# Attention scores contracted over 64 partitions, two units at a time in two row tiles of TensorE

## What was changed

The stack holds 8 heads in partitions 0 to 63 and 8 heads in partitions 64 to 127, in half the free dimension, and there is one for each batch. A score matmul contracts over 62 or 64 partitions of one half. `both` issues a maxima unit and a transposed unit that lie in opposite halves matmul by matmul in turns; 33 of the 48 units of each kind go through it, 11 groups of heads with three parts each. The parts of a maxima unit are taken in another order. The casts of the identity and of the mask go from VectorE to ScalarE, the stack memsets are halved in size and divided anew between VectorE and GpSimd, two of the loads change places, and the order of calls on all engines is written anew (in the diff only a piece of TensorE's is shown).

```diff
-ROWS_HI, ROWS_MID, ROWS_LO = 0, 64, 33
-ROW_STEP = 4
-ROW_MAX = 126
+HROWS = 64
+ROWS_HI, ROWS_MID, ROWS_LO = 0, 5, 2
+ROW_STEP = 8
+ROW_MAX = 62
 NSTACK = 3
 EW = 2 * D
 NPE = E // 2
-WARM = 0
...
+A_PARTS = (1, 2, 0)
...
-        qk_st = ring("qk_st", 3, [P, H, 2, T], F32R)
+        qk_st = ring("qk_st", NB, [P, HH, 2, T], F32R)
...
+                k = b % 2
+                if b < 2:
+                    sp.wait_ge(q_st_set.sem, q_st_set.at(b))
                 else:
-                    sp.wait_ge(b_ready.sem, b_ready.at(b - 3))
+                    sp.wait_ge(q_late_set.sem, q_late_set.at(b - 2))
+                sp.wait_ge(k_st_set.sem, k_st_set.at(b))
                 sp.wait_ge(hi_ready.sem, hi_ready.at(b))
...
-                rows = [qk_st[i][row:row + ROW_STEP * (HD - 1) + 1:ROW_STEP, :, :, :].rearrange("d h n t -> d (h n t)").bitcast(F32)
+                rows = [qk_st[b][row:P:ROW_STEP, :, :, :].rearrange("d h n t -> d (h n t)").bitcast(F32)
                         for row in (ROWS_HI, ROWS_MID, ROWS_LO)]
...
-                    sp.dma_start(q_st[b % 3][ROW_MAX + r:ROW_MAX + r + 1, hf * HH:(hf + 1) * HH, :].bitcast(F32),
+                    sp.dma_start(q_st[b][ROW_MAX + r:P:HROWS, hf * G:(hf + 1) * G, :].bitcast(F32),
                                  m_hl[hf][:, r, :].bitcast(F32)).then_inc(m_landed[hf].sem, 16)
...
             section(1)
+            inputs(1)
             inputs(0)
+            section(3)
             section(2)
...
+            def a_score(b, c, k, g):
+
+                n, bank_ = A_PARTS[k], query_bank(b, PARTS * c + k)
+                rows = slice(HROWS * (c % 2), HROWS * (c % 2) + ROW_MAX)
                 if n == 0:
-                    mm(bank_[:, :], ident_b[:, :], above_b[:, :], start=True, stop=False)
+                    h = G * (c // 2) + g
+                    return mm(bank_[:, g * P:(g + 1) * P], q_st[b][rows, h, 0:P],
+                              k_st[b][rows, h, 0:P], start=False, stop=g == G - 1)
+                h = G * (c // 2) + 2 * n - 2 + g
+                return mm(bank_[:, g * T:(g + 1) * T], q_st[b][rows, h, P:T],
+                          k_st[b][rows, h, :], start=g == 0, stop=False)
+
+            def a_mask(b, c, k):
+
+                bank_ = query_bank(b, PARTS * c + k)
+                if A_PARTS[k] == 0:
+                    return mm(bank_[:, :], ident_b[:, :], above_b[:, :], start=True, stop=False)
+                own = bank_[:, :].rearrange("p (g t x) -> p g t x", g=2, t=NT)[:, :, 1, :]
+                return mm(own, ident_b[:, :], above_b[:, 0:2 * P].rearrange("p (g x) -> p g x", g=2),
+                          start=False, stop=True)
...
+            def a_unit(b, c, k):
+
+                a_waits(b, PARTS * c + k)
+                if A_PARTS[k] == 0:
+                    a_mask(b, c, k)
                     for g in range(G):
-                        h = G * c + g
-                        last = mm(bank_[:, g * P:(g + 1) * P], q_st[i][0:ROW_MAX, h, 0:P],
-                                  k_st[i][0:ROW_MAX, h, 0:P], start=False, stop=g == G - 1)
+                        last = a_score(b, c, k, g)
                 else:
-                    for g in (2 * n - 2, 2 * n - 1):
-                        h = G * c + g
-                        mm(bank_[:, (g % 2) * T:(g % 2 + 1) * T], q_st[i][0:ROW_MAX, h, P:T],
-                           k_st[i][0:ROW_MAX, h, :], start=g % 2 == 0, stop=False)
-                    own = bank_[:, :].rearrange("p (g t x) -> p g t x", g=2, t=NT)[:, :, 1, :]
-                    last = mm(own, ident_b[:, :], above_b[:, 0:2 * P].rearrange("p (g x) -> p g x", g=2),
-                              start=False, stop=True)
+                    for g in range(2):
+                        a_score(b, c, k, g)
+                    last = a_mask(b, c, k)
                 last.then_inc(a_ready.sem, 1)
...
+            def b_score(b, c, n, g):
+
+                bank_ = SB[(PARTS * c + n) % 2]
+                rows = slice(HROWS * (c % 2), HROWS * (c % 2 + 1))
                 if n < 2:
-                    for g in (2 * n, 2 * n + 1):
-                        h = G * c + g
-                        last = mm(bank_[:, (g % 2) * T:(g % 2 + 1) * T], k_st[i][:, h, 0:P],
-                                  q_st[i][:, h, :], start=True, stop=True)
-                else:
-                    for g in range(G):
-                        h = G * c + g
-                        last = mm(bank_[:, g * P:(g + 1) * P], k_st[i][:, h, P:T],
-                                  q_st[i][:, h, P:T], start=True, stop=True)
+                    h = G * (c // 2) + 2 * n + g
+                    return mm(bank_[:, g * T:(g + 1) * T], k_st[b][rows, h, 0:P],
+                              q_st[b][rows, h, :], start=True, stop=True)
+                h = G * (c // 2) + g
+                return mm(bank_[:, g * P:(g + 1) * P], k_st[b][rows, h, P:T],
+                          q_st[b][rows, h, P:T], start=True, stop=True)
+
+            def b_unit(b, c, n):
+
+                b_waits(b, PARTS * c + n)
+                for g in range(2 if n < 2 else G):
+                    last = b_score(b, c, n, g)
                 last.then_inc(b_ready.sem, 1)
...
+            def both(ab, ac, bb, bc, k):
+
+                a_waits(ab, PARTS * ac + k)
+                b_waits(bb, PARTS * bc + k)
+                if A_PARTS[k] == 0:
+                    a_mask(ab, ac, k)
+                for g in range(2 if k < 2 else G):
+                    a_last = a_score(ab, ac, k, g)
+                    b_last = b_score(bb, bc, k, g)
+                b_last.then_inc(b_ready.sem, 1)
+                if A_PARTS[k] != 0:
+                    a_last = a_mask(ab, ac, k)
+                a_last.then_inc(a_ready.sem, 1)
...
-            a_unit(1, 1, 0)
-            b_unit(0, 0, 0)
-            b_unit(0, 0, 1)
             inputs(2)
-            a_unit(1, 1, 1)
-            a_unit(1, 1, 2)
-            b_unit(0, 0, 2)
+            both(1, 1, 0, 0, 0)
+            both(1, 1, 0, 0, 1)
             queries_keys(2)
-            b_unit(0, 1, 0)
-            a_unit(1, 2, 0)
-            b_unit(0, 1, 1)
-            a_unit(1, 2, 1)
-            b_unit(0, 1, 2)
+            both(1, 1, 0, 0, 2)
+            both(1, 2, 0, 1, 0)
+            both(1, 2, 0, 1, 1)
+            both(1, 2, 0, 1, 2)
             weighted(0, 0)
...
+            def mask():
+                act.wait_ge(loaded[1].sem, loaded[1].at(0))
+                run(ident_b[:, :], ident, ACT.Copy)
+                act.wait_ge(loaded[2].sem, loaded[2].at(0))
+                run(above_b[:, :].rearrange("p (g x) -> p g x", g=G),
+                    cut["above"].unsqueeze(1).to_broadcast([P, G, P]), ACT.Copy).then_inc(above_set.sem, 1)
...
-                vec.memset(above_b[:, :], 0.0).then_inc(warm_set.sem, 1)
                 vec.memset(ones_r[:, :].bitcast(F32), 1.0).then_inc(consts_set.sem, 1)
                 vec.memset(eb_st[:, :].bitcast(F32), 0.0).then_inc(bias_zeroed.sem, 1)
-                vec.memset(q_st[0][:, :, :].bitcast(F32), 0.0).then_inc(q_st_set.sem, 1)
-
-            def mask():
-                dve.wait_ge(loaded[1].sem, loaded[1].at(0))
-                vec.tensor_copy(ident_b[:, :], ident)
-                dve.wait_ge(loaded[2].sem, loaded[2].at(0))
-                dve.wait_ge(p2qk_ready.sem, p2qk_ready.at(0))
-                vec.tensor_copy(above_b[:, :].rearrange("p (g x) -> p g x", g=G),
-                                cut["above"].unsqueeze(1).to_broadcast([P, G, P])).then_inc(above_set.sem, 1)
+                for i in range(2):
+                    vec.memset(q_st[i][:, :, :].bitcast(F32), 0.0).then_inc(q_st_set.sem, 1)
...
-                c, n = SLOTS[slot]
+                c, k = SLOTS[slot]
+                n = A_PARTS[k]
...
             key_constants(0)
             key_constants(1)
-            query_constants(1)
+            key_constants(2)
+            query_constants(2)
+            key_constants(3)
+            query_constants(3)
             value_constants()
-            key_constants(2)
...
-        return a.reshape((H, HD) + a.shape[1:]).swapaxes(0, 1).reshape(a.shape)
+
+        return a.reshape((2, 2, G, HD) + a.shape[1:]).transpose(
+            (1, 3, 0, 2) + tuple(range(4, 3 + a.ndim))).reshape(a.shape)
```

More of the change, by code:

```diff
@@ L457, in _ @@
             mm = nc.tensor.matmul
[L459 to L462, removed]
             def first_warm(n):
@@ L809, in _ @@
+            both(2, 0, 0, 3, 2)
+            both(2, 1, 1, 0, 0)
+            queries_keys(3)
+            both(2, 1, 1, 0, 1)
+            both(2, 1, 1, 0, 2)
             weighted(0, 3)
[L810 to L813, removed]
+            both(2, 2, 1, 1, 0)
+            both(2, 2, 1, 1, 1)
+            values(3)
             by_token(0, 0)
-            inputs(3)
             by_token(0, 1)
-            a_unit(2, 2, 0)
@@ L833, in _ @@
-            b_unit(1, 3, 0)
-            a_unit(2, 3, 2)
+            both(2, 3, 1, 2, 1)
```

(179 more changed lines are left out.)

156 lines of the change are left out of this document (53 added, 103 removed).

## The computation

```python
x = layernorm(x + linear_attention(x))
q_in = rope(x)
q, k, v = q_in @ Wq.T + bq, q_in @ Wk.T + bk, x @ Wv.T + bv        # 16 heads of 8
scores = einsum('bqhd,bkhd->bhqk', q, k) / sqrt(8)
attn = softmax(where(causal, scores, -inf))
x1 = layernorm(x + (attn @ v) @ Wo.T + bo) * w1 + b1
top_gates, top_idx = top_k(softmax(x1 @ gate_w.T + gate_b), 2)
moe = sum(select(x1 @ expert_w.T + expert_b, top_idx) * top_gates)
x = layernorm(layernorm(x1 + moe) * w2 + b2 + x)
```

## The kernel as it stood

| | before |
|---|---|
| median of 3 runs | 151.43 us (151.36 to 151.49) |
| the profiled execution | 151.26 us |
| span of its slowest core | 149.7 us (cores: 143.6 to 149.7) |
| TensorE busy | 115.0 us, 77% of the span |
| TensorE weight loads (PEld) | 92.4 us, 62% |
| VectorE | 104.6 us, 70% |
| ScalarE | 63.2 us, 42% |
| GpSimd | 83.7 us, 56% |
| shares in the chain of waits | TensorE 48%, VectorE 18%, DMA 13%, issue 11% |

### Profiler output for the unedited kernel

One profiled execution on the slowest core, in us unless ns is written; L12 is line 12 of the kernel. 1 busy time (PEld: TensorE's weight loads), 2 busy tenths in 40 slices (PEclk: granted clock), 3 DMA queues, 4 the chain that ended last, 5 costly groups with the idle time before them and its releaser, 6 DMA issues.

```text
span 149.7 us, 3458 instructions; the slowest of 8 cores (143.6 to 149.7 us)
## 1 busy us (share of the span) xinstructions
PE 115.0 (77%) x953; PEld 92.4 (62%) x953; DVE 104.6 (70%) x319; ACT 63.2 (42%) x147; POOL 83.7 (56%) x112
## 2 busy tenths in 40 slices
PE   0596555983998998899979999999987948986000
PEld 0355322662787885689858888889875937576000
DVE  4928978461989976394886585986794578467971
ACT  3072002327020776355753755728596243314010
POOL 7999822617900886308386234585588774436051
PEclk9999997799699999999999999999999995599755
DMA  3994000043230015000240000000000001000002
GB/s 92 225 316 177 8 0 2 4 109 114 70 128 4 13 31 180 8 7 0 67 152 0 4 4 0 11 2 0 4 4 0 0 7 37 0 0 15 25 0 72
DMA packets 5941, 7.09 MB, mean 47 GB/s; under 512 B 417, under 2 KB 4769, under 8 KB 5922
## 3 DMA queue, kind: packets, MB, share of 16 engines
q1 hardware_dynamic: 5778, 6.77, 15.3%
q10 hardware_dynamic: 144, 0.10, 0.4%
HBM read 3.07 MB, written 0.52 MB: 24 GB/s over the span
## 4 chain that ended last, share of the span: by engine, by line
PE 48%; DVE 18%; DMA 13%; issue 11%; POOL 2%; ACT 2%; SPq 1%; DVEq 1%; POOLq 1%; ACTq 0%
DMA qk_st<-hl 11%; PE bank L731 6%; PE bank L603 4%; PE bank L662 4%; PE bank L598 3%; DVE mx L1337 3%; PE bank L646 3%; DMA pack<-params 3%; PE bank L641 3%; PE bank L595 2%; PE bank L484 2%; PE bank L703 2%; DVE x_in L1448 2%; PE bank L729 2%; PE bank L565 2%
## 5 line engine op out<-in xcount | busy, mean ns | idle before, releaser
L1337 DVE TENSOR_REDUCE mx<-bank 128x2 f32<-128x512 f32 (+1 forms) x48 | 31.2, 680 | 8.4 <-PE bank L598 5.0
L1009 ACT ACTIVATE shared<-bank 128x512 f32<-128x512 f32 x48 | 27.5, 594 | 17.2 <-PE bank L641 9.1
L1771 POOL TENSOR_SCALAR_AFFINE_SELECT shared<-shared 128x1024 f32<-128x1024 f32 x16 | 17.5, 1092 | 16.4 <-ACT shared L1009 16.4
L1752 POOL TENSOR_SCALAR ve<-mv 128x2 f32<-128x2 f32 x16 | 3.5, 217 | 29.5 <-DVE mv L1260 29.4
L731 PE MATMUL bank<-w_hl,x_hl 128*128 128x256 f32 x96 | 17.0, 297 | 0.0
L603 PE MATMUL bank<-qk_st 126*128 126x256 f32 x64 | 14.9, 320 | 0.1
L731 PEld LDWEIGHTS bank<-w_hl,x_hl 128*128 128x128 f32 x96 | 14.9, 206 | 0.0
L641 PE MATMUL bank<-qk_st 128*128 128x256 f32 x64 | 14.5, 316 | 0.0
L1754 POOL TENSOR_TENSOR rs<-ve,half_neg 128x2 f32<-128x2 f32 x16 | 11.5, 717 | 2.4
L598 PE MATMUL bank<-qk_st 126*128 126x128 f32 x64 | 12.5, 320 | 0.0
L662 PE MATMUL bank<-shared,v_aug 128*32 128x256 f32 x128 | 10.5, 391 | 0.5 <-POOL shared L1771 0.5
(11 more groups left out here) (145 smaller groups left out, 262.9 us busy)
## 6 DMA issues: line engine op xcount, KB each, us to landing
qk_st<-hl SPq DMA_DIRECT2D x12, 256.0 KB
pack<-params SPq DMA_DIRECT2D x1, 780.0 KB, 12.1
pack<-params SPq DMA_DIRECT2D x1, 705.0 KB, 10.4
shared<-xt SPq DMA_DIRECT2D x2, 256.0 KB, 3.8
x_in<-x SPq DMA_DIRECT2D x2, 256.0 KB, 9.7
out<-u_lin SPq DMA_DIRECT2D x4, 128.0 KB, 1.8
pack<-params SPq DMA_DIRECT2D x1, 385.0 KB, 6.2
qk_st<-m_hl SPq DMA_DIRECT2D x16, 8.0 KB
```

Source lines behind the costliest of these rows:

```text
L1009: run(dst, src, ACT.Exp, scale=SCALE).then_inc(b_used.sem, 1)
L1337: vec.tensor_reduce(dst, query_bank(b, slot)[:, :].rearrange("p (g x) -> p g x", g=heads), AX.X, ALU.max).then_inc(a_used.sem, 1)
L1771: gp.affine_select(out=blocks, in_=blocks, compare_op=ALU.is_ge, fill=0.0, base=0, pattern=[[0, 2 * G], [1, P]], channel_multiplier=-1).th ...
```

## Timing with the edit

Run time went down by 1.2%.

The changed kernel takes 149.74 us (median of 20 runs, 148.84 to 151.46), against 151.71 us of the kernel before in 20 runs beside it: the ratio is 0.9883, with a 95% interval of 0.9849 to 0.9917, so it is 1.2% or about 1.8 us faster. The forecast was 147.0 us, 2.9% faster.

A forecast was written before the change was run, and what follows sets the result against it. The prediction took TensorE to set the pace from the first score units to the last paired one. From 151.4 us it took 4.8 + 0.5 - 0.9 = 4.4 us, giving 147.0 us, range 142.5 to 151.5.

The forecast's parts named there:

- TensorE as the bound there: From the first score units to the last paired one, TensorE sets the pace: busy all 18 us between 79 and 97 us.
- The work itself stays: In the 33 pairs of score units, columns, masks, reductions and exponentials stay the same; with full overlap the transposed part vanishes.
- a ceiling of 9.7 us: Score units on TensorE: fully overlapped halves save 0.88 us for each of 11 head groups, 9.7 us at most.
- half, 4.8 us: Paired score units: half the ceiling, 4.8 us, since weight loads may not overlap and pairs wait for two free banks.
- coarser turns: On TensorE, transposes and experts wait behind pairs, which gives back about 0.9 us.
- The moved casts and memsets: At the start, moved casts and halved memsets save about 0.5 us; the first stack transfer still waits for the projection chain.
- The transfers: Stack transfers, 5.35 us in the chain, move the same bytes into twice as many partitions: counted as nothing.
- The way to the other side: In the 33 pairs, halves hardly overlap and each pair adds about 0.1 us of wait: 154.7 us; chance of slower 0.17.

## Review

### Why the time fell by less than forecast, and from another place

The change made the kernel 1.2% faster (ratio 0.9883, interval 0.9849 to 0.9917); forecast were 147.0 us, 2.9% faster. The main cause of the measured gain is the start, not the row tiles: in the kernel before, VectorE's casts of the identity and the mask, ahead of the first denominators, were held by a 3.5 us memset on GpSimd on five or six of the eight cores, and took up to 3.8 us in place of 0.23 us. The change took these casts to ScalarE and ended the stack's memsets ahead of them. On the kernel before, moving only the casts measured a ratio of 0.983 (0.975 to 0.9909), and moving only that one memset to where GpSimd idles 0.9815 (0.9747 to 0.9883). The row tiles gave nothing net: with every score matmul at full height and all else changed, the stage from the first to the last score unit took 79.3 us against 79.6 us, and the kernel 148.21 us against 149.74 us, a difference that lies mostly ahead of that stage and behind it.

- **What bounds the score stage.** The prediction took TensorE as the bound there, from the first score unit to the last paired one. That holds where units are paired: between 79 and 97 us of the changed kernel TensorE is busy for 16.67 of 18 us, VectorE for 13.22 and ScalarE for 10.72.
- **"The work itself stays" was the step that failed.** It counted the same columns and masks, let the transposed unit of each of 33 pairs vanish for a ceiling of 9.7 us, and took half, 4.8 us. The overlap is there, better than assumed: the partner in the other half adds 3 ns, weight load and all, and 22 pairs of two matmuls and 11 of four, at 0.117 and 0.111 us each, hide 22 x 0.234 + 11 x 0.444 = 10.0 us. But the mask and all other work stay at full height, and each change of shape costs, 0.19 us into half height and 0.09 us out of it, for which the sum had no term. On one core the trace has 41 entries from full height and 42 exits: 41 x 0.19 + 42 x 0.09 = 11.6 us. Of these, 6.3 us fall between the first transposed and the last maxima unit, and there the row tiles do gain: 43.4 us against 45.4 us at full height. The other 5.3 us are paid by the units that stand alone, 15 of each kind, which hide nothing. Where 4.8 us were expected off the score stage, the row tiles left it as it was (79.6 us against 79.3 us at full height), and with the new order it grew from 76.7 to 79.6 us.
- The Trainium skill's page "TensorEngine Tiling (Array Packing)", section "Key Properties", says that tiles load weights and multiply in parallel, and that changing the tiling mode drains TensorE. The trace agrees with both: 3 ns for the partner, 0.19 and 0.09 us for the changes.
- **The clock was not in the sum.** With row tiles all eight cores ran partly at the lower level between 42 and 54 us (mean granted clock of 0.52 to 0.75 in the first half of that stretch); with full-height scores in the same order, in the new stack and in the old one, all eight had 1.00 there. The core with 3.4 us at that level in its score stage took 78.0 us for it, those with 6.8 us 79.6 us, those with 10.2 us 80.6 us; without the loss it would be 76 to 77 us by these points (an estimate), so about half of the 4.8 us was there and the clock took it back. Ahead of that fall, from 36 to 42 us, TensorE was busy for 5.64 to 6.00 of 6 us on seven of the eight cores (5.10 on the other), with full-height scores for 4.75 to 5.30. Why row tiles bring the clock down there was not taken apart.
- **The new order has a price too.** With the new order, the old stack and every score matmul at full height the score stage was 78.5 us, against 76.7 us before, and against 75.1 to 75.2 us on the three cores of before that kept the full clock in it: the last batch's maxima come some 7 us sooner, and its transposed units then stand for 22 us with no maxima unit beside them (12.9 us before). The prediction booked 0.9 us for coarser turns; the order cost at least 1.8 us.
- **The moved casts and memsets were mis-sized.** The prediction gave them 0.5 us, since the first stack transfer still waits for the same projections. That chain does stay, but the projections wait for the denominators, and those waited for the held casts: the first maxima unit moved from 36.45 to 33.35 us, 3.1 us. With the casts alone moved on the kernel before it came at 33.7 us.
- The Trainium skill's page "SBUF — State Buffer", section "Who interferes with whom", says that VectorE's casts can enter a mode that uses the ports it shares with GpSimd, and that whichever engine comes first keeps them for its whole instruction while the other blocks. The trace agrees: the cast that started at 14.51 us, behind a memset of 14.47 us, took 3.55 us; the one at 14.03 us, ahead of it, 0.23 us.
- **The transfers were booked as nothing.** They fell from over 5 us in the chain to a median of 3.3 us, with the same bytes in twice as many partitions. With the new order and the old layout the first unit came at 34.7 us behind a transfer of 5.72 us, with the new layout and full-height scores at 32.45 us; how much of that is the transfer's and how much the granted clock's, which differed ahead of it, was not run.
- **The way to the other side** was half right: it priced halves that don't overlap and a wait of 0.1 us for each pair. The halves overlap, and the cost is the change of shape; the score stage did grow, by 2.9 us, for the most part by the new order, and it was the start that kept the sum on the faster side.

Two readings on the way were wrong. That half height halves a matmul's speed fell with the steps inside a unit, 117 ns at either height. That VectorE waited for the load of the constants fell with the moved memset: the load stayed and the late cores were gone. What remains open is why each core's clock falls when it does.

### What to carry to other kernels

Before splitting a matmul stream into row tiles, count how often it returns to full height: here a change into half height and back cost 0.28 us, more than the 0.23 us that a pair of two 256-column matmuls hid. Three pairs that shared two such changes gained (0.91 us hidden for 0.56 us), units that stood alone only paid. So the masks have to take the same shape, or the half-height work has to stand in long runs. Compare the granted clock of both kernels by stage before calling a change of engine time a gain or a loss. Read the duration of a small VectorE operation core by core, not only its idle time: a cast that takes 3.55 us on some cores and 0.23 us on others is being held by another engine, and then moving either of the two is the cheap change. Take the parts of a large change one at a time on the old kernel; one moved call gave at least as much as the rewrite.

### What the runs showed of the hardware that was not expected

- Two row tiles run side by side without being issued in turns: four matmuls of 128 columns in one half and then four in the other, issued in that order, started about 13 ns apart in pairs.
- The hold of VectorE's cast by a memset that reads nothing is a matter of some tenths of a microsecond in who starts first: in two executions casts of the identity recorded up to 14.07 us ran free of the memset of 14.5 us, and those from 14.26 us on were held by it. So cores of one execution fall in two groups, about 14.5 and 18.2 us for the same operation.
- Moving 256 KB within SBUF, three such transfers one behind the other, took 5.4 to 5.7 us in the chain into 8 partitions, and 3.3 us (median from issue to landing) into 16.
